# Row maxima of attention from the f16 high parts, four heads at once in row groups of TensorE

## The edit

A step now computes, for the four heads of one 128-row chunk of `qk_hi`, the scores of 128 queries against 512 keys: four products of 32 rows each, on partitions 0, 32, 64 and 96, into the four banks of the two `s_max` tiles, from the f16 high parts alone and straight from `qk_hi`. Two reductions over two banks each give half maxima, and once in 16 steps a `min` joins the halves. A group of four heads takes 16 steps, one at every odd r, so the steps run one group of heads and three steps (LEAD) ahead. The first exponential comes behind 19 steps where it came behind 11. The scores that are exponentiated are computed as before.

```diff
--- before.py
+++ after.py
@@ -73,10 +73,10 @@
 RING = 4
 LAG = 3
 DVE_PAIRS = (7,)
-SM_USES = GPB + 1
-
-SM_AHEAD = 3
-ROW_AT = 8 - SM_AHEAD
+GH = 4
+STEPS = 2 * GPB
+LEAD = 3
+ROW_AT = 4
 POOL_PAIRS = tuple(r for r in range(8) if r not in DVE_PAIRS)
 
 
@@ -110,7 +110,8 @@
     k_st = [sb(f"k_st{e}", [P, L], F16) for e in range(NST)]
     p32 = sb("p32", [P, RING, 2, TILE], F32)
     p_lo = [sb(f"p_lo{i}", [P, 2, TILE], F16) for i in range(RING)]
-    neg_max = sb("neg_max", [P, 2, GPB], BF16)
+    neg_half = sb("neg_half", [P, 2, GH, GPB, 2], BF16)
+    neg_max = sb("neg_max", [P, 2, GH, GPB], BF16)
     mrow = [sb(f"mrow{i}", [GPB, P], F16) for i in range(2)]
     bias3 = sb("bias3_att", [NB, D], BF16)
     o_sum = [sb(f"o_sum{i}", [P, TG, HD], F32) for i in range(2)]
@@ -219,6 +220,7 @@
     v_in = sem("v_in")
     sm_full = sem("sm_full")
     sm_free = sem("sm_free")
+    nm_done = sem("nm_done")
     mrow_full = sem("mrow_full")
     mrow_done = sem("mrow_done")
     mrow_in = [sem(f"mrow_in{i}") for i in range(2)]
@@ -256,10 +258,11 @@
         task, part, parts = dense[b].get((h, r), (None, 0, 0))
         return task if part == parts - 1 else None
 
-    def max_step(h, r, last):
-
-        n, i = divmod(8 * h + r + 8 + SM_AHEAD, 8)
-        return (n, i) if n < H or not last else None
+    def max_step(b, h, r):
+
+        at = 8 * (H * b + h) + r
+        q = STEPS + LEAD + at // 2
+        return q if at % 2 and q < NB * KC * STEPS else None
 
     def v_places(half, j, lo_part):
 
@@ -508,6 +511,8 @@
                 elif kind == "qk":
                     if part == 0 and task[1] == 0:
                         pe.wait_ge(bg_lo, sp_at[b, ("x", task[2], 3)] + 1)
+                    if part == 0 and task[2] == 0:
+                        pe.wait_ge(stack_in[NST - 1], 16 * HEAD_DMAS * (HEADS_OF_SLOT * b + task[1] % KC + 1))
                     mm = cols_product(out[:], task[1], task[2], range(2 * part, 2 * part + 2))
                 else:
 
@@ -516,31 +521,39 @@
                 if part == parts - 1:
                     mm.then_inc(bg_full, 1)
 
-            def scores_for_max(b, h, i):
-
-
-                q, k = q_st[h % NST], k_st[h % NST]
+            rows_made = 0
+
+            def scores_for_max(q):
+
+                (b, g), (i, j) = divmod(q // STEPS, KC), divmod(q % STEPS, 2)
+                if i == 0 and j == 0 and b:
+                    pe.wait_ge(bg_lo, max(sp_at[b - 1, ("qk", c, 1)] for c in (g, KC + g)) + 1)
+                if q:
+                    pe.wait_ge(sm_free, 2 * q)
+                if rows_made:
+                    pe.wait_ge(mrow_done, rows_made)
+                for e in range(GH):
+                    part = slice(e * HD, (e + 1) * HD)
+                    mm = nc.tensor.matmul(s_max[e // 2][:, e % 2, :], qk_hi[part, g, i * P:(i + 1) * P],
+                                          qk_hi[part, KC + g, j * TILE:(j + 1) * TILE], start=True, stop=True)
+                mm.then_inc(sm_full, 1)
+
+            def row_of_maxima(n, steps):
+                nonlocal rows_made
+                group, e = divmod(n, GH)
+                pe.wait_ge(nm_done, group + 1)
+                pe.wait_ge(sm_free, 2 * steps)
+                if rows_made:
+                    pe.wait_ge(mrow_done, rows_made)
+                rows_made += 1
+                nc.tensor.matmul(s_max[0][0:GPB, 0, 0:P], neg_max[:, group % 2, e, :], t["ident_row"][:],
+                                 start=True, stop=True).then_inc(mrow_full, 1)
+
+            def scores_for_exp(b, h, i):
+
+                half, kc = i // 8, i % 8
                 if i == 0:
                     pe.wait_ge(stack_in[h % NST], b * (16 * HEAD_DMAS * HEADS_OF_SLOT) + 16 * HEAD_DMAS * (h // NST + 1))
-                if i == 1:
-                    pe.wait_ge(mrow_done, b * H + h + 1)
-                else:
-                    pe.wait_ge(sm_free, b * (GPB * H) + GPB * h + max(i - 1, 0) + 1)
-                for j in range(2):
-                    mm = nc.tensor.matmul(s_max[(SM_USES * h + i) % 2][:, j, :], q[0:STACK, i * P:(i + 1) * P],
-                                          k[0:STACK, j * TILE:(j + 1) * TILE], start=True, stop=True)
-                mm.then_inc(sm_full, 1)
-
-            def row_of_maxima(b, h):
-                e = h % 2
-                pe.wait_ge(sm_free, b * (GPB * H) + GPB * h + GPB + 1)
-                nc.tensor.matmul(s_max[(SM_USES * h + GPB) % 2][0:GPB, 0, 0:P], neg_max[:, e, :], t["ident_row"][:],
-                                 start=True, stop=True).then_inc(mrow_full, 1)
-
-            def scores_for_exp(b, h, i):
-
-                half, kc = i // 8, i % 8
-                if i == 0:
                     pe.wait_ge(mrow_in[h % 2], b * (8 * H) + 16 * (h // 2 + 1))
 
                 pe.wait_ge(exp_done, b * (16 * H) + 16 * h + i + 1)
@@ -577,13 +590,13 @@
                 for h in range(H):
                     for r in range(8):
 
-                        step = max_step(h, r, last)
-                        late_step = r in (ROW_AT, ROW_AT + 1)
+                        step = max_step(b, h, r)
+                        late_step = r == ROW_AT + 1
                         first = r % 4 == LAG and (h, r) in dense[b]
                         if first:
                             dense_piece(b, h, r)
                         if step and not late_step:
-                            scores_for_max(b, *step)
+                            scores_for_max(step)
                         scores_for_exp(b, h, 2 * r)
                         scores_for_exp(b, h, 2 * r + 1)
                         if r >= LAG:
@@ -593,9 +606,9 @@
                         elif b:
                             use_pair(b - 1, H - 1, r - LAG + 8)
                         if r == ROW_AT and (h + 1 < H or not last):
-                            row_of_maxima(b, h + 1)
+                            row_of_maxima(H * b + h + 1, min(STEPS + LEAD + 4 * (H * b + h) + r // 2, NB * KC * STEPS))
                         if step and late_step:
-                            scores_for_max(b, *step)
+                            scores_for_max(step)
                         if (h, r) in dense[b] and not first:
                             dense_piece(b, h, r)
 
@@ -634,11 +647,11 @@
                     mm.then_inc(wk_full, 1)
             pe.wait_ge(consts, 2)
             pe.wait_ge(r_lo, R_END)
-            for i in range(GPB):
-                scores_for_max(0, 0, i)
-            row_of_maxima(0, 0)
-            for i in range(SM_AHEAD):
-                scores_for_max(0, 1, i)
+            for q in range(STEPS):
+                scores_for_max(q)
+            row_of_maxima(0, STEPS)
+            for q in range(STEPS, STEPS + LEAD):
+                scores_for_max(q)
             pe.wait_ge(k_rows, NST)
             for b in range(NB):
                 window(b)
@@ -712,10 +725,10 @@
 
             def take_row(b, h):
                 act.wait_ge(mrow_full, b * H + h + 1)
-                nc.scalar.copy(mrow[h % 2][:], s_max[(SM_USES * h + GPB) % 2][0:GPB, 0, 0:P]).then_inc(mrow_done, 1)
+                nc.scalar.copy(mrow[h % 2][:], s_max[0][0:GPB, 0, 0:P]).then_inc(mrow_done, 1)
 
             def place_row(b, h):
-                act.wait_ge(mrow_done, b * H + h + 2)
+                act.wait_ge(mrow_done, b * H + h + 1)
                 act.dma_start(q_st[h % NST][STACK:STACK + 1, :].rearrange("p (i n) -> p i n", i=GPB),
                               mrow[h % 2][:]).then_inc(mrow_in[h % 2], 16)
 
@@ -959,11 +972,20 @@
                     dve.wait_ge(x1_ready, (b - 1) * 8 + n - 1)
                 nc.vector.tensor_tensor(gated[n % 2], product, gate[:], ALU.mult).then_inc(free, 1)
 
-            def take_max(b, h, i):
-                e = h % 2
-                dve.wait_ge(sm_full, b * (GPB * H) + GPB * h + i + 1)
-                nc.vector.tensor_reduce(neg_max[:, e, i:i + 1], s_max[(SM_USES * h + i) % 2][:], AX_XY, ALU.max,
-                                        negate=True).then_inc(sm_free, 1)
+            def take_max(q):
+
+                group, (i, j) = q // STEPS, divmod(q % STEPS, 2)
+                dve.wait_ge(sm_full, q + 1)
+                for pair in range(2):
+                    nc.vector.tensor_reduce(neg_half[:, group % 2, 2 * pair:2 * pair + 2, i, j], s_max[pair][:], AX_X,
+                                            ALU.max, negate=True).then_inc(sm_free, 1)
+
+            def join_halves(q):
+
+                e = q // STEPS % 2
+                dve.wait_ge(sm_free, 2 * (q + 1))
+                nc.vector.tensor_tensor(neg_max[:, e], neg_half[:, e, :, :, 0], neg_half[:, e, :, :, 1],
+                                        ALU.min).then_inc(nm_done, 1)
 
             def low_part(b, h, r):
                 dve.wait_ge(exp_done, b * (16 * H) + 16 * h + 2 * r + 4)
@@ -993,19 +1015,21 @@
                             use_late(task[1])
                         elif task:
                             split_bg(b, task)
```

(44 more changed lines are left out.)

## The program it belongs to

```python
def attention(h, Wqkv, bqkv, Wproj, bproj):
    qkv = (h @ Wqkv + bqkv).reshape(B, L, 3, H, HD)      # B=4, L=1024, H=16, HD=32
    q, k, v = jnp.moveaxis(qkv, 2, 0)
    attn = jnp.einsum('blhd,bmhd->bhlm', q, k) * HD ** (-0.5)
    attn = jax.nn.softmax(attn, axis=-1)
    out = jnp.einsum('bhlm,bmhd->blhd', attn, v).reshape(B, L, D)
    return out @ Wproj + bproj

x = x + gate_msa * attention(modulated_layernorm(x))     # then an MLP with exact GELU
# the second layer: masked forward and backward MLPs, then a GELU MLP, all with layer norms and gates
```

## Where the time went without the edit

| | before |
|---|---|
| time, median of 3 runs | 2796.91 us (2794.69 to 2799.86) |
| profiled execution: time | 2796.24 us |
| profiled execution: span | 2794.4 us |
| granted TensorE clock, mean | 0.971 |
| PE busy | 2603.2 us (93%) |
| DVE busy | 1697.9 us (61%) |
| ACT busy | 984.9 us (35%) |
| POOL busy | 1183.3 us (42%) |

### Its profile

The page is one execution under the profiler, slowest core; times in us unless marked ns, Lnnn a source line. Parts: engine busy times, 40 slices in busy tenths (PEclk is TensorE's granted clock), DMA queues, the critical chain, the costliest instruction groups (busy, mean ns, idle before and its releaser), DMA issues.

```text
span 2794.4 us, 47495 instructions
## 1 busy us (share of the span) xinstructions
PE 2603.2 (93%) x19242; PEld 1368.1 (49%) x19448; DVE 1697.9 (61%) x2457; ACT 984.9 (35%) x1717; POOL 1183.3 (42%) x791
## 2 busy tenths in 40 slices
PE   8899999989998998987689999999999999999997
PEld 6455555545554555444344444444444444444443
DVE  3366777777777777787275565335653365533654
ACT  3235555555556555466242122111221111211221
POOL 1046887878787877999410121002110031100310
PEclk9878999999999999999789999999999999999999
DMA  3131102210031001210242000100001000100001
GB/s 138 37 127 62 25 23 70 67 28 24 24 105 39 24 24 49 84 30 13 98 172 99 8 8 31 38 1 8 8 31 39 0 8 8 50 20 0 8 8 68
DMA packets 47481, 119.48 MB, mean 43 GB/s; under 512 B 10031, under 2 KB 10183, under 8 KB 41854
## 3 DMA queue, kind: packets, MB, share of 16 engines
q1 hardware_dynamic: 46238, 116.26, 12.7%
q10 hardware_dynamic: 1024, 0.13, 0.0%
HBM read 72.04 MB, written 18.96 MB: 33 GB/s over the span
## 4 chain that ended last, share of the span: by engine, by line
PE 49%; DVE 1%; issue 0%; DMA 0%; POOL 0%; DVEq 0%; POOLq 0%
PE hid L1243 24%; PE acc L1258 24%; PE tp L1223 2%; DMA fx<-x_dram 0%; DVE fh_lo L1378 0%; DVE fh_hi L1376 0%; DVE fgated L1431 0%; DVE fstats L1399 0%; DVE wf_lo L1387 0%; DVE xn L1414 0%; POOL frstd L1344 0%; DVE fx L1434 0%; DVE fmv L1404 0%; DVE fvar_eps L1406 0%; DVEq L1432 0%
## 5 line engine op out<-in xcount | busy, mean ns | idle before, releaser
L825 POOL TENSOR_TENSOR p_lo<-p 128x1024 f16<-128x1024 f32 x448 | 867.2, 1953 | 345.4 <-ACT p L739 344.6
L739 ACT ACTIVATE p<-s_exp 128x512 f32<-128x512 f32 x1024 | 562.5, 596 | 482.2 <-PE s_exp L547 472.7
L965 DVE TENSOR_REDUCE neg_max<-s_max 128x1 bf16<-128x1024 f32 x512 | 621.3, 1220 | 163.2 <-PE s_max L530 152.5
L1293 ACT ACTIVATE fr<-hid,cols 128x512 f32<-128x512 f32 x256 | 176.0, 688 | 966.6 <-PE hid L1243 964.7
L1344 POOL TENSOR_TENSOR frstd<-fvar_eps,minus_half 128x4 f32<-128x4 f32 x25 | 25.5, 1022 | 1073.3 <-DVE fvar_eps L1406 1073.3
L1376 DVE CAST a_hi<-fr 128x512 f16<-128x512 f32 x256 | 122.9, 480 | 566.1 <-ACT fr L1293 566.0
L1243 PE MATMUL hid<-fh_hi,wf_hi 128*128 128x512 f16 x1024 | 389.1, 380 | 6.6 <-DVE fh_lo L1378 6.6
L1243 PE MATMUL hid<-fh_hi,wf_lo 128*128 128x512 f16 x1024 | 388.9, 380 | 4.0 <-issue 0.2
L1258 PE MATMUL acc<-wf_hi,a_lo 128*128 128x512 f16 x1024 | 388.1, 379 | 3.0
L1258 PE MATMUL acc<-wf_hi,a_hi 128*128 128x512 f16 x1024 | 388.1, 379 | 0.0
L1258 PE MATMUL acc<-wf_lo,a_hi 128*128 128x512 bf16 x968 | 366.9, 379 | 0.0
(11 more groups left out here) (183 smaller groups left out, 3058.1 us busy)
## 6 DMA issues: line engine op xcount, KB each, us to landing
fx<-x_dram SPq DMA_DIRECT2D x10, 1024.0 KB, 4.8
fgates<-in_w SPq DMA_DIRECT2D x10, 1024.0 KB, 4.8
xt<-in_x SPq DMA_DIRECT2D x8, 1024.0 KB, 9.1
q_st<-qk_hi SPq DMA_DIRECT2D x128, 64.0 KB, 2.0
k_st<-qk_hi SPq DMA_DIRECT2D x128, 64.0 KB, 2.0
xr<-in_x SPq DMA_DIRECT2D x32, 256.0 KB, 3.4
x_dram<-xr SPq DMA_DIRECT2D x32, 256.0 KB, 2.4
out<-fx SPq DMA_DIRECT2D x8, 1024.0 KB, 5.1
```

Source lines behind the costliest of these rows:

```text
L739: nc.scalar.activation(p32[:, r % RING, i % 2, :], s_exp[i % 2][:], ACT.Exp, scale=SCALE).then_inc(exp_done, 1)
L825: nc.gpsimd.tensor_tensor(p_lo[r % RING][:].rearrange("p c n -> p (c n)"), flat, flat.bitcast(BF16)[:, 1::2], ALU.subtract).then_inc(lo_po ...
L965: nc.vector.tensor_reduce(neg_max[:, e, i:i + 1], s_max[(SM_USES * h + i) % 2][:], AX_XY, ALU.max, negate=True).then_inc(sm_free, 1)
L1293: nc.scalar.activation(r32[n % 4][:], src, func, bias=bias, scale=scale).then_inc(r32_full, 1)
```

## Forecast, written ahead of the run

The prediction took TensorE to set the pace of the attention part. From 2797 us it took off 58 us for cheaper steps and added 36 us for the longer start: 2775 us, range 2725 to 2835.

## Timing with the edit

The edit cost 2.6% of the run time.

| | before | after |
|---|---|---|
| time, median | 2798.39 us (2794.69 to 2801.1) | 2870.73 us (2870.01 to 2871.39) |
| ratio | 1 | 1.0259, 95% interval 1.0242 to 1.0277 |
| profiled span | 2794.4 us | 2867.8 us |
| granted clock, mean | 0.971 | 0.944 |
| PE busy | 2603.2 us | 2560.6 us |

The kernel became 72 us slower. By the two traces 33.7 us of it lie in front of the first exponential, 34.7 us between the first and the last, and 5.0 us behind. TensorE's busy time fell by 42.6 us and bought nothing.

The account below looks back on a forecast made before the run.

Parts of the forecast that it names:

- A step of four products costs 0.48 us instead of 0.86: Products for the maxima, TensorE: four started together on row groups cost 0.12 + 0.31 + 0.05 us, giving back 0.38 us a step.
- TensorE sets the pace, so 80% of 73 us pass through: Attention part, first three batches: 192 steps free 73 us of TensorE, of which 58 us shorten the kernel; last batch nothing.
- The longer start costs 36 us: Before the first exponential: 19 steps of 3.1 us, 59 us, move it from 145.6 to near 182 us.
- The strongest other side: Products start one after another, or the drain takes the whole gain; only the longer start remains, about 2833 us; slower 0.29.

## Afterwards

### Why the prediction was wrong

The main cause, outright. The change frees TensorE only in the slots of even r (a slot is one of the eight pairs of score tiles of a head), where little of its time reaches the end. It pays with 34 us of a longer start and with a small product, the one that turns the maxima into a row, at a place where everything waits for it. Two runs cut the products for the maxima of the kernel before from 512 to 128 columns, 0.32 us of TensorE's time a slot. In the even slots alone this gave 12.6 us (ratio 0.9961, 0.9946 to 0.9975), in the odd slots alone 31.9 us (0.9884, 0.9868 to 0.9901). The change takes 0.43 us from each even slot and leaves 0.43 us in each odd one, so about 17 us were to be had (12.6 x 0.43 / 0.32, an estimate), not 58.

By the traces the 72 us are 33.7 us in front of the first exponential, 34.7 us between the first and the last (the window), and 5.0 us behind. The start was foreseen. The window was forecast to become 58 us shorter and became 34.7 us longer: nearly the whole miss lies there. TensorE's clock, which stood at its lower level for 112 us more of the window than before, goes with part of it; no run separates its share (below).

**A step of four products costs 0.48 us instead of 0.86: right, slightly high.** In a dense head, one whose slots also hold pieces of the projections, it costs 0.43 us at full clock, 0.11 us to enter and 0.32 us until the next product starts. The estimate came from a 3-row product in the trace of before, but for its last 0.05 us, which came from no row. The Trainium skill says in "TensorEngine Tiling (Array Packing)", section "Key Properties", that a change of tiling mode drains TensorE. By that rule a price stands at each edge of a step, and the trace agrees, with 0.11 us at the first edge and 0.32 instead of 0.215 us at the second.

**TensorE sets the pace, so 80% of 73 us pass through: wrong, and this step failed.** The even slots passed on 16% of 80 us in the kernel before. I read the 80% off averages: GpSimd idle 50.6 us in 260, ScalarE waiting for TensorE's scores. But a slot ends with whatever is last in that slot. See the slot r = 2 in a dense head (batch 1, head 5), before:

```profile
585.90 0.38 PE L434 MATMUL bg<-h_lo,wa_hi 128*128 128x512 bf16 x1
586.11 0.60 PE L530 MATMUL s_max<-k_st,q_st 96*128 96x512 f16 x2
586.31 0.69 ACT L667 ACTIVATE qk_hi<-bg,qk_bias_att 128x512 f16<-128x512 f32 x1 [0.87 <-PE bg L434]
586.55 0.60 PE L547 MATMUL s_exp<-q_st,k_st 97*128 97x512 f16 x2
586.97 1.09 ACT L739 ACTIVATE p<-s_exp 128x512 f32<-128x512 f32 x2
```

and after:

```profile
633.33 0.38 PE L437 MATMUL bg<-h_lo,wa_hi 128*128 128x512 bf16 x1
633.54 0.60 PE L560 MATMUL s_exp<-q_st,k_st 97*128 97x512 f16 x2
633.75 0.69 ACT L680 ACTIVATE qk_hi<-bg,qk_bias_att 128x512 f16<-128x512 f32 x1 [0.87 <-PE bg L437]
634.33 1.08 ACT L752 ACTIVATE p<-s_exp 128x512 f32<-128x512 f32 x2
634.47 0.75 DVE L944 SCALAR_TENSOR_TENSOR qk_lo<-bg,qk_bias_att,qk_hi 128x512 f16<-128x512 f32 x1 [0.62 <-ACT qk_hi L680]
635.14 0.41 DVE L1002 TENSOR_REDUCE o_sum<-pv 128x128 f32<-128x256 f32 x1
635.28 0.39 PE L437 MATMUL bg<-h_hi,wa_hi 128*128 128x512 f16 x1 [0.70 <-DVE qk_lo L944]
```

Without the two products the scores start 0.21 us after the last dense product (633.33 to 633.54) and not 0.65 us (585.90 to 586.55). The exponentials, though, start 1.00 us after it (634.33) and not 1.07 us (586.97): ScalarE first takes the high part out of the bank, 0.69 us, in both. Of 0.43 us saved, 0.07 arrived. And the next dense piece waits for the bank, until VectorE has made the low part from it (635.28). In slots without a dense piece ScalarE's two exponentials of 0.6 us set the length, and TensorE waited for them: its weight loads for the scores waited 97.2 us for exponentials between 220 and 1380 us after, and 65.4 us between 180 and 1300 us before. In the last batch most heads take 14.7 us before, and with all the products for the maxima cut to a quarter heads 6 to 14 took 14.1 to 15.2 us: there the cut of TensorE's time bought nothing.

**The move of the row product was not in the sum at all.** This small product, once a head, turns the maxima into a row. It went from r = 5, behind the dense piece (the piece of the projections) of r = 4, to r = 4, ahead of that piece, and waits for both reductions of the latest step. After:

```profile
637.12 2.36 DVE L980 TENSOR_REDUCE neg_half<-s_max 128x2 bf16<-128x1024 f32 x2 [1.48 <-PE s_max L537]
...
639.59 0.22 PE L549 MATMUL s_max<-ident_row,neg_max 128*8 128x128 bf16 x1 [0.19 <-issue]
639.74 0.39 PE L437 MATMUL bg<-h_hi,wa_hi 128*128 128x512 f16 x1
...
641.04 0.60 PE L560 MATMUL s_exp<-q_st,k_st 97*128 97x512 f16 x2
641.24 0.69 ACT L680 ACTIVATE qk_hi<-bg,qk_bias_att 128x512 f16<-128x512 f32 x1 [1.65 <-remote]
641.83 0.24 ACT L728 CAST mrow<-s_max 8x128 f16<-8x128 f32 x1
...
641.98 0.58 ACT L752 ACTIVATE p<-s_exp 128x512 f32<-128x512 f32 x1
```

Where the view says "<-remote" it does not tell what ended the wait; the last product of the piece, due at 640.83, is missing from it. The products with the values before the row product end their strides at 639.23, the reductions at 639.48, the row product starts at 639.59: 0.36 us of wait and 0.15 us of the product push the dense piece, the scores and the exponentials behind it. ScalarE copies the row ahead of these exponentials, 0.15 us more. The distance from the exponentials of r = 4 to those of r = 5 grew by 0.89 us, from 2.58 to 3.47. The last 0.23 us of it are those that the interval before had seemed to save: the kernel before, with the even slots cut, shows the same 0.23 us leave one interval and come back in the next.

Over the 48 heads of the first three batches this distance grew from 122.2 to 170.1 us, by 47.9. With the wait cut to the one reduction that matters it was 152.5 us, 17.6 less, and the kernel took 2853.97 us, 17 us less than the changed one. With nothing but the even slots cut in the kernel before it was 134.3 us, 12.1 more than before. The 18.2 us between these two lie where the row product and ScalarE's copy now stand, and 7 us more of the lower clock level lie there too; no run put the row product back, so its share is not shown.

**The longer start costs 36 us: right.** It cost 33.7 us to the first exponential (145.6 to 179.3 us), 19 steps of 3.09 us. Nothing behind it made up for it. With the four products on the full array each step of the start took 1.28 us more at the lower clock and the first exponential came 23.4 us later still. Between 120 and 180 us the granted clock is 0.54: nearly all of this start ran at the lower of the two levels, 1.2 GHz, behind waits of 2.5 us in front of each step.

**The clock was not in the sum either.** In the window TensorE was at the lower level for 89 us before and for 201 us after. In one head that ran at both levels with the same work, 3.2 us at the lower level made it 1.14 us longer, 0.36 us each. If that held everywhere, the 71 us more of the first three batches would be some 25 us, an estimate from this one place; in the last batch, 41 us more of the lower level went with 1.4 us more of time. The clock also bears on the run with the even slots cut: there the distance from r = 2 to r = 3 grew by 15.4 us over 48 heads, with 34 us at the lower level in it where there had been 14. So the small worth of the even slots may in part be the clock's; these runs do not separate it from what a slot waits for. Behind the last exponential the kernel after was 5.0 us longer, with 13 us more at the lower level.

**The strongest other side was "about 2833 us", a gain of zero.** It left out that a rearrangement can also cost between the first and the last exponential. The measured time lies 38 us above that.

**Still open.** With the short wait for the row product, and VectorE's two reductions of a step put into two slots, the kernel took 2851.16 us; between the first and the last exponential lie 1204.6 us, still 11.4 us more than before, where about 17 us less were to be had. The place of the row product and the clock are what the traces show there; no run separates them. Putting the reductions into two slots took 4.2 us off head 4 of batch 1 and added 7.7 us to heads 7, 11 and 12, where the step of r = 1 then waited 1.5 to 1.7 us for the moved reduction; the whole showed no difference beyond its interval. With the step's products on the full array each 0.43 us added to a step cost 0.35 us, while time cut from the odd slots of the kernel before gave 40%; why these two differ is not known.

### What to carry to other kernels

Work removed from a busy engine is worth what the slot that it left was waiting for. Cut the same work in one half of the slots and then in the other, and look at the distance between two events of the loop, before trusting an average busy share. Look at the granted clock of both kernels as well: here one head, with the same work, took 1.14 us longer where the clock had fallen for 3.2 us. When operations are grouped to be cheaper, count what the coarser unit adds: a longer filling at the start, one generation of buffers instead of two, and small dependent products that now wait for the whole unit. Let a small product that the next stage waits for wait only for the buffer that it overwrites; here that alone was 17 us.

### What the runs showed of the hardware

- Four 32-row products of 512 columns on partitions 0, 32, 64 and 96, into four banks, started together; the next full-array product came 0.32 us after them, and they started 0.11 us late behind the full-array product ahead. Four products on the full array took four strides of 0.215 us, 0.86 us; the four on row groups took 0.43 us with both edges.
- The same four took 0.61 us at the lower clock level in the start, against 0.40 us at the higher one (the view's lengths, tails included).
- The kernels with less work for TensorE had a lower mean granted clock: 0.971 before, 0.949 with the products for the maxima cut to a quarter of their columns, 0.944 after the change. Between the first and the last exponential the lower level held for 89, 199 and 201 us.
- After the same work and the same wait of 0.73 us the clock stayed up in one batch and fell in the next, for 3.2 us; the head took 18.24 and 19.42 us.
